# A conditioner chunk and half of the expert weights' splits moved across the border from dense to expert steps

### What is the reference?

```python
def bi_wkv(r, k, v, w, u, time_emb):      # r = x, k = v = f, time_emb = cond
    tf = sigmoid(sum(time_emb, -1))[:, None, None]
    decay = exp(-exp(w))[None, :] * (0.5 + 0.5 * tf[:, :, 0])
    ek = exp(minimum(k, 30.0)); ekv = ek * v
    # nf, df: scans of ekv and ek along the rows, a = a * decay + e; nb, db: the same backwards
    euk = exp(minimum(u + k, 30.0))
    num, den = nf + nb - ekv + euk * v, df + db - ek + euk
    return sigmoid(r) * (num / maximum(den, 1e-8)) * (0.8 + 0.2 * tf)

def ffn0(x, gate_w, up_w, down_w):         # fp8 quantised in blocks of 32, I = 2048
    h = silu(mx_linear(x, gate_w)) * mx_linear(x, up_w)
    return mx_linear(h, down_w)

def ffn1(x, router_w, Wa, Wb):             # 8 experts of rank 128, the best 2 are kept
    p = softmax(x / norm(x) @ router_w)
    combine = normalised(top_2(p))
    return sum(combine[:, e, None] * (x @ Wa[e] @ Wb[e]) for e in range(8))

x = x + ffn0(bi_wkv(x, f, f, L0_w, L0_u, cond), gate_w, up_w, down_w)
x = x + ffn1(bi_wkv(x, f, f, L1_w, L1_u, cond), router_w, Wa, Wb)
```

### Which lines change?

Late chunk 24 begins two steps ahead of the first expert step: its turn is put among the last down products (into `ps_m`), its exponentials and first scans behind the dense steps. The later late chunks begin at steps 2, 4, 6, ... 14 instead of 2, 4, 7, 10, 12, 14, 16. The halves of parts 4 to 7 are made in expert steps 0, 1, 3 and 5, and the sync engine loads parts 6 and 7. The last residual sum comes behind VectorE's part of the first expert. The first expert's first product moves from dense step LASTS + 18 to LASTS + 16, and `turned_weights(0)` behind the late chunk's exponentials.

```diff
 def late_conditioner_steps():
     lags = {"f": 0, "a1": 1, "a2": 1, "a3": 2, "ln": 2, "b": 3}
-    begins = (0, 2, 4, 7, 10, 12, 14, 16)
+    begins = (-2, 2, 4, 6, 8, 10, 12, 14)
...
-    SPLITS = {LASTS + 13 + n: (2 * n, 2 * n + 1) for n in range(4)}
+    SPLITS = {LASTS + 13 + n: (2 * n, 2 * n + 1) for n in range(2)}
+    SECOND_SPLITS = {0: 4, 1: 5, 3: 6, 5: 7}
...
+            for part in (6, 7):                                    # sync engine, behind the dense steps
+                sp.wait_ge(s_wlo, part - 1)
+                sp.dma_start(raw[part % 2]..., moe_b_v[:, 2 * (part % 4):2 * (part % 4) + 2, :])...
...
+            cond_ekv((NB + 2) * KC, 0)                             # GpSimd, ahead of the expert steps
+            cond_euf((NB + 2) * KC, 0)
...
+                if g in SECOND_SPLITS:                             # ScalarE, expert_step, behind tables(LOG_EXP)
+                    split_high(SECOND_SPLITS[g])
...
+            tables(LOG_EXP)                                        # ScalarE, ahead of the expert steps
+            late_ft((NB + 2) * KC, 0, ps_m)
+            late_exp((NB + 2) * KC, 0)
+            turned_weights(0)
+            cond_ini(1, (NB + 2) * KC, 0, 2, 1)
+            cond_ini(1, (NB + 2) * KC, 0, 2, 0)
             act.wait_ge(s_h, 16 * NB)
-            turned_weights(0)
             spread_copy(0, 0)
...
                 expert(b, e)                                       # VectorE, expert_step
+                if g == 0:
+                    sum_x1(len(GROUPS) - 1)
...
                     cond_min(j * KC + c, c)
+                if g in SECOND_SPLITS:
+                    split_low(SECOND_SPLITS[g])
                 if following and e == AT_ROUTER:
                     routers[b + 1] = router(b + 1)
...
-                if u in SUMS:                                      # VectorE, dense steps
+                if u in SUMS and SUMS[u] + 1 < len(GROUPS):
                     sum_x1(SUMS[u])
...
+            cond_min((NB + 2) * KC, 0)                             # VectorE, ahead of the expert steps
+            cond_a1(1, (NB + 2) * KC, 0, 2)
+            cond_a2(1, (NB + 2) * KC, 0, 2)
...
                 pe.wait_ge(s_mlo, b * NE + (e + 1))                # TensorE, second
+                if b == 0:
+                    pe.wait_ge(s_wlo, 5 + e // 2)
...
+                    if g == 0:                                     # TensorE, expert_step, ahead of cond_x
+                        pe.wait_ge(s_fT, (NB + 2) * KC + 1)
...
-                if u == LASTS + 18:                                # TensorE, dense steps
+                if u == LASTS + 16:
                     pe.wait_ge(s_wlo, 4)
                     pe.wait_ge(s_ylo, KC)
                     first(0, 0)
+                if u == LASTS + 16:
+                    pe.wait_ge(s_fT, (NB + 2) * KC)
+                    cond_f((NB + 2) * KC, 0, ps_m)
                 if u == LASTS + 17:
                     turn_weights(0)
                 if u == LASTS + 18:
                     pe.wait_ge(s_fT, (NB + 2) * KC)
                     spread(0, 0)
-            pe.wait_ge(s_wlo, 8)
```

More of the change, by code:

```diff
@@ L537, in _ @@
                     load_rows(0)
+            for part in (6, 7):
+                sp.wait_ge(s_wlo, part - 1)
+                sp.dma_start(raw[part % 2].rearrange("p (e c) -> p e c", e=2), moe_b_v[:, 2 * (part % 4):2 * (part % 4) + 2, :])\
+                    .then_inc(s_raw[part % 2], 16)
             sp.wait_ge(s_lgt, 1)
@@ L841, in rows_tanh, with late_ft @@
                 nc.scalar.activation(th_of(b, c), bank_, ACT.Tanh, scale=0.5).then_inc(s_th, 1)
-            def late_ft(j, c):
+            def late_ft(j, c, bank_=ps_t):
                 act.wait_ge(s_ftr, j + 1)
@@ L849, in late_ft @@
                 act.wait_ge(s_cd, (j - 1) * NCD)
-                nc.scalar.activation(chunk_buffers(j, c)[1], ps_t[:, :], ACT.Copy).then_inc(s_fT, 1)
+                nc.scalar.activation(chunk_buffers(j, c)[1], bank_[:, :], ACT.Copy).then_inc(s_fT, 1)
             def late_exp(j, c):
```

### What did one profiled run look like?

One profiled execution on the slowest core, in us unless ns is written; L12 is line 12 of the kernel. 1 busy time (PEld: TensorE's weight loads), 2 busy tenths in 40 slices (PEclk: granted clock), 3 DMA queues, 4 the chain that ended last, 5 costly groups with the idle time before them and its releaser, 6 DMA issues. The chain is left out here.

```text
span 968.4 us, 11749 instructions
## 1 busy us (share of the span) xinstructions
PE 825.2 (85%) x3842; PEld 397.1 (41%) x3842; DVE 774.4 (80%) x1246; ACT 559.4 (58%) x880; POOL 545.2 (56%) x467
## 2 busy tenths in 40 slices
PE   3236687787798999999999999999859979979998
PEld 2113343333343444444444444454324434534443
DVE  7996899998999899899888898886873677687321
ACT  5565556746677565666655666465543826657221
POOL 4447776676666566566566666573642633824411
PEclk9999799899899999999999999999989989989999
DMA  6122322222241361322422233211664012000011
GB/s 207 33 108 55 87 77 55 76 65 67 69 106 33 71 188 36 66 55 66 131 65 55 65 90 75 55 34 23 142 194 131 1 44 87 0 35 10 1 44 43
DMA packets 111764, 68.94 MB, mean 71 GB/s; under 512 B 86980, under 2 KB 92120, under 8 KB 111064
## 3 DMA queue, kind: packets, MB, share of 16 engines
q1 hardware_dynamic: 105896, 62.95, 24.5%
q10 hardware_dynamic: 5808, 5.25, 1.8%
HBM read 38.82 MB, written 8.39 MB: 49 GB/s over the span
## 5 line engine op out<-in xcount | busy, mean ns | idle before, releaser
L591 POOL TENSOR_TENSOR qp<-qp,scale 128x512 f32<-128x512 f32 x128 | 134.3, 1049 | 180.4 <-DVE qp L1092 178.8
L585 POOL TENSOR_TENSOR qp<-src,rinv 128x512 f32<-128x512 f32 x128 | 151.0, 1180 | 81.1 <-DVE rinv L1123 79.1
L1321 PE MATMUL ps_gate<-wg,yT 128*128 128x512 f16 x768 | 189.5, 400 | 2.5 <-ACT silu L768 2.5
L1321 PE MATMUL ps_o<-wd,hx 128*128 128x512 f16 x768 | 178.6, 383 | 8.6 <-DMA hx<-split 8.6
L1321 PE MATMUL ps_up<-wu,yT 128*128 128x512 f16 x768 | 178.5, 383 | 8.2 <-DVE src L1099 8.2
L759 ACT ACTIVATE ps_o<-qp 128x512 f32<-128x512 f32 x128 | 76.8, 600 | 114.2 <-DVE qp L1092 112.3
L676 ACT ACT_TABLE_LOAD x95 | 121.9, 1283 | 15.5 <-PE ps_gate L1321 11.6
L1321 PEld LDWEIGHTS ps_gate<-wg,yT 128*128 128x128 f16 x768 | 78.5, 103 | 96.2 <-issue 16.5
L1321 PEld LDWEIGHTS ps_up<-wu,yT 128*128 128x128 f16 x768 | 75.3, 99 | 98.9 <-DVE src L1099 11.1
L1321 PEld LDWEIGHTS ps_o<-wd,hx 128*128 128x128 f16 x768 | 75.4, 99 | 98.1 <-DMA hx<-split 9.3
L596 POOL TENSOR_TENSOR split<-qp,split 128x512 f16<-128x512 f32 x80 | 101.8, 1273 | 10.5 <-ACT split L752 10.3
(11 more groups left out here) (220 smaller groups left out, 1241.6 us busy)
## 6 DMA issues: line engine op xcount, KB each, us to landing
f_nat<-in_fside_BxSxS_dram SPq DMA_DIRECT2D x5, 1024.0 KB, 6.2
src<-in_L_ffn_gate_w_dram SPq DMA_DIRECT2D x16, 256.0 KB, 2.7
x_nat<-in_x_dram SPq DMA_DIRECT2D x4, 1024.0 KB, 9.0
x_res<-in_x_dram SPq DMA_DIRECT2D x16, 256.0 KB, 2.7
src<-in_L_ffn_up_w_dram SPq DMA_DIRECT2D x16, 256.0 KB, 2.6
src<-in_L_ffn_down_w_dram SPq DMA_DIRECT2D x16, 256.0 KB, 3.1
x_dram<-x_res SPq DMA_DIRECT2D x16, 256.0 KB, 2.8
x_nat<-x_dram SPq DMA_DIRECT2D x3, 1024.0 KB, 5.1
```

The source lines that it names most:

```text
L585: nc.gpsimd.tensor_tensor(blocks(qp[:, u % 4, :]), blocks(src[:, u % 4, :]), spread(rinv[:, u % 4, :]), ALU.mult).then_inc(s_qp, 1)
L591: nc.gpsimd.tensor_tensor(at, at, spread(scale[:, u % 4, :]), ALU.mult).then_inc(s_deq, 1)
L1321: ins = t.matmul(bank_, lhs(a, k), rhs(c, k), start=first and k == 0 and n == 0, stop=last and k == nk - 1 and n == 2)
```

### How fast was the old version?

| what | value |
|---|---|
| time, median of 3 runs | 970.61 us (969.75 to 971.14) |
| the profiled execution's own time | 970.38 us |
| its span | 968.4 us |
| TensorE matmul busy | 825.2 us (85%) |
| VectorE busy | 774.4 us (80%) |
| ScalarE busy | 559.4 us (58%) |
| GpSimd busy | 545.2 us (56%) |
| second products, L1476 | 384 matmuls, 93.0 us |

### What happened to the run time?

The kernel needs nearly the same time, 0.3% less.

The kernel after took 969.17 us (median of 22 runs, 966.62 to 972.73); the kernel before, run beside it, 971.61 us (22 runs, 969.32 to 975.94). The ratio is 0.997, 95% interval 0.9958 to 0.9983: a gain of about 0.3%.

A forecast was written before the change was run, and what follows sets the result against it. The last dense steps were taken as bound by a VectorE-to-TensorE chain, expert steps mostly by TensorE. Terms -5.7 + 1.7 + 1.7 - 2.3 = -4.6 us gave 966.0 us, between 961.5 and 970.5.

The forecast's parts named there:

- Minus 5.7 us for the low halves that leave the last dense steps: Last dense steps: four low halves leave VectorE's queue ahead of the last roundings, taking 5.7 us off the chain.
- Plus 1.7 us in step 0: Expert step 0: one moved part on VectorE delays the first second-expert product by 1.7 us.
- slower case: Steps 0, 5, 6 become VectorE-bound, waits bring half-paced products, the routing weights' turn eats most gain: 973 us; slower 0.13.
- Plus 1.7 us in step 5: Expert step 5, ahead of the router: one moved part lengthens TensorE's existing 3.43 us wait by 1.7 us.
- The waiting turn of the routing weights and the expert product moved away cancel: Last down products: waiting behind the later turn was taken to cancel the gain from moving the expert product earlier.
- Minus 2.3 us for the late waits in the third batch: Late third batch: late chunks end two steps earlier, so waits of 0.80 and 1.49 us go, minus 2.3 us.

### Why was the prediction right, and where its sum was not?

966.0 us was forecast, between 961.5 and 970.5; the time was 969.17 us, 2.44 us less than before where 4.6 were forecast. The direction and the range held, but the gain came from another place than the sum said: its largest term brought nothing and a smaller one carried the gain, so that the number held is in good part luck.

**The main cause** of the net gain is that the late conditioner chunks end two steps earlier, so that VectorE has 6.66 us less to do in the first four steps of the third batch, and TensorE no longer waits for it there: these steps took 28.45 us before and 24.93 us after, 3.52 of the 3.58 us by which the profiled executions differ from the start of the changed stretch. With only the later chunks put back to their old steps, everything else as after, the kernel took 971.42 us (ratio to before 0.9992, interval 0.9978 to 1.0005), and the time from the third batch's first product to the end went from 104.62 back to 108.17 us (108.14 before). The rest of the change cancelled: moving the halves alone cost 3.46 us (975.44 us), and the early chunk with the moves that go with it took these back (971.42 us with both). The later chunks were not moved alone into the kernel before, so what they are worth without the rest is not shown.

**"Minus 5.7 us for the low halves that leave the last dense steps"** was right about the stretch only with the rest of the change in place, and wrong about the time. Putting the halves back there made the stretch up to the last down products 5.78 us longer, and yet that kernel took 969.38 us (ratio 0.9964, interval 0.9946 to 0.9981), as fast as with the halves moved. Moved alone, into the kernel before, they shortened the stretch by 3.31 us and made the kernel slower: 975.44 us (1.0026, 1.0009 to 1.0043). The step that failed is the one that let most of the 5.7 us stand: the expert steps took them all back.

**"Plus 1.7 us in step 0"** was too little. The forecast counted the low half of the first moved part as VectorE's work; that took 1.22 us, but VectorE had first waited 1.02 us for ScalarE's high half, which the forecast left out. TensorE stood for 2.96 us, and the twelve products behind that wait took 4.43 us where 2.75 is the full pace (granted clock 0.61). From the end of the down products to the third expert's first product, 2.65 of the 4.53 us gained in front were lost. The forecast named half-paced products after longer waits only in its slower case; they belonged in the likeliest one.

**"Plus 1.7 us in step 5"** was right for the part and left out a second cost. From the first product of expert 6 to that of expert 7 it took 9.08 us before, 10.73 us with the part and no chunk, so 1.65 us more, and 12.42 us after. The rest is the late chunk that now begins in step 6: its turn goes into the bank of the spread, and the copy that frees the bank stands on ScalarE behind work that waits for VectorE, which is in the router. With that chunk and without the part it was 11.29 us.

**"The waiting turn of the routing weights and the expert product moved away cancel"**: the turn does delay the last down products, and turning them first let these end 4.10 us earlier. But the first product of the second weights then came only 0.52 us earlier, held by VectorE's scans of the early chunk and by the same low half. The delay lay mostly beside the path, so leaving it out of the sum was about right; of the time (967.73 us, interval overlapping that of the kernel after) no difference can be claimed. What the expert product moved away is worth by itself no run shows.

**"Minus 2.3 us for the late waits in the third batch"** was the right mechanism and too small: 3.52 us. The forecast added up the two listed waits, 0.80 and 1.49 us. A third wait of 0.69 us and a chunk's turn (0.50 us of TensorE from its start to the next) in the first of these steps go as well. It also left out what the same move costs in the second batch, where the chunks now begin in steps 8 and 10: from the second product of expert 7 to the router products it took 28.25 us after, 26.64 before, and 26.65 with the later chunks back at their old steps. These 1.61 us are nearly the whole of the 1.68 us that the kernel after was still ahead at the second product of expert 7.

**Still open** is why kernels whose last down products end between 23.08 and 32.96 us from the same point begin the third batch within 0.64 us of each other (156.26 to 156.90 us, before and after among them; only the one with the halves alone moved is at 159.71). They lose their lead in different places. The kernel after lost it to the waits in steps 9 to 11 (0.80, 0.72 and 1.77 us, where before has one of 1.40). The one with the later chunks at their old steps was 2.11 us ahead of before at the second product of expert 7 and lost 1.64 us of that in the second batch's router products and those behind them, 9.56 us against 7.92, at a lower granted clock (0.64 against 0.78). Each kernel has one trace, so whether this happens in its other executions is not shown.

### What carries over to other kernels?

Work taken out of one engine's queue ahead of a visible wait is only worth its time if the place that it goes to has that much idle time; count the path through that place too, with the half-paced products that follow a new wait. Here the net gain was that of ending the off-path chunks two steps earlier, and the 5.78 us won in front left nothing in the time. When a change has several parts, the timeline between fixed points (a product that both kernels have) shows where time is won and given back; which part is worth keeping takes a run with that part put back, since one part can pay for another: moving the halves cost 3.46 us alone, and with the rest of the change in place nothing that the times show.

### What did the runs show of the hardware?

VectorE's scans and GpSimd's elementwise products took turns. In the kernel after, ahead of step 0, a timeline of both engines:

```profile
727.55 1.22 DVE L1019 TENSOR_TENSOR_SCAN fwd_n<-dec,wg 128x512 f32<-128x512 f32 x1 [1.09 <-POOL wg L608]
727.59 2.24 POOL L614 TENSOR_TENSOR wg<-wu,wg 128x512 f32<-128x512 f32 x1
728.69 2.23 DVE L1026 TENSOR_TENSOR_SCAN ps_up<-dec,ini,fwd_d 128x512 f32<-128x512 f32 x1
```

The same GpSimd product takes 1.27 us and the same scan 1.26 us elsewhere in this trace. Here GpSimd's began 0.04 us after a scan and ended about 1.1 us after it; the next scan ended 1.09 us after GpSimd's. The Trainium skill, "SBUF — State Buffer", section "Who interferes with whom", says that a VectorE instruction with two SBUF inputs contends with a GpSimd instruction that reads SBUF, and that what they share is held by an exclusive lock; the 2.24 and 2.23 us agree with that. In step 5 the three scans took 1.84, 2.11 and 2.12 us (before: 1.32, 2.10 and 2.12) beside two GpSimd subtractions (4.10 us together in both kernels), so VectorE's busiest step is longer than its instructions' usual times.

TensorE ran at half its clock behind waits of 6.11 us (after) and 3.43 us (before) in step 6: from 785 to 790 us the granted clock was 0.50 and 0.66, so the 1.2 GHz level for all or most of that time. Products behind shorter waits were in part half-paced too: behind 2.48 us at the last down products (granted clock 0.76 over their 7.04 us) and behind 2.96 us in step 1 (0.61 over 4.43 us); behind waits of 1.40 us (before) and 1.77 us (after) in the second batch they took the full-paced 2.76 us. Behind the 32 narrow router products (128x9, f32) there was no wait, and yet the twelve products that follow them in the third batch took 4.44 us after, at a granted clock of 0.61; in the execution with the halves back in the dense steps the same twelve took 2.75 us, at 1.00. Such a difference of 1.69 us between two single traces is larger than some of the gains told here.
